# A two-stream transformer with a routed expert layer: eight of eighteen tiles normalised and routed inside the expert rounds, and gates spread through device memory

### What is the reference?

```python
h = concatenate([tok(x), txt(x_txt)], axis=1)
h = h + attn(_layernorm(h))
h = h + ffn(_layernorm(h))

def ffn(x, ...):
    shared_out = _swiglu(xf @ shared_gate_up.T) @ shared_down.T
    affinity = jax.nn.sigmoid(xf @ gate_w.T)
    _, sel = jax.lax.top_k(affinity + expert_bias, 3)
    sel_aff = jnp.take_along_axis(affinity, sel, axis=1)
    gating = sel_aff / (sel_aff.sum(axis=-1, keepdims=True) + 1e-09)
    combined = jnp.einsum('td,efd->tef', xf, expert_gate_up)
    expert_out = jnp.einsum('tef,edf->ted', _swiglu(combined), expert_down)
    sel_out = jnp.take_along_axis(expert_out, sel[:, :, None], axis=1)
    return shared_out + jnp.einsum('tk,tkd->td', gating, sel_out)
```

### What was edited?

Three of the six groups (ten tiles) are normalised, transposed and multiplied by the routing weights ahead of the experts. The other three only get their attention output added there; their moments, normalisation, transposes, logits and high and low parts are done within rounds 8 to 19, and their routing in rounds 20 to 26. For the logits of these tiles ScalarE loads the sigmoid's table and then silu's again, in round 19. The first chunk still spreads its gates by the select matmul. For the five others the gates are transposed, written to device memory, and each expert's row is read back into all 128 partitions, into a ring of eight buffers in SBUF, so these rounds have no select matmul. VectorE multiplies silu by the gate first, then by the up product. The last chunk has 336 columns. The loop is gone: all 102 rounds are written out. The down product waits for its low part only at its third matmul.

```diff
+LAST_CHUNK = T0 + TXT_TOKENS - (CHUNKS - 1) * CHUNK
...
-ROUTE_STEPS = {**{r: [(1, r - 1)] for r in range(1, 9)}, 9: [(2, 0)], 10: [(2, 1)], 11: [(2, 2), (2, 3)], 12: [(2, 4)],
-               13: [(2, 5), (2, 6)], 14: [(2, 7)]}
-GATE_STEPS = {10: 1, 12: 2, 15: 3, 16: 4, 17: 5}
+LATE_BANKS = {2: 2, 3: 3, 4: 4, 5: 5}
+
+
+ROUTE_STEPS = {**{r: [(1, r - 1)] for r in range(1, 8)}, **{r: [(2, r - 20)] for r in range(20, 27)}}
+
+
+GATE_STEPS = {9: 1, 10: 3, 27: 2, 28: 4, 29: 5}
+LATE_GATE_BANK = 5
+
+
+STATS_STEPS = {8: 3, 9: 4, 10: 5}
+APPLY_STEPS = {10: 3, 11: 4, 12: 5}
+TURN_STEPS = {12: 3, 14: 4, 16: 5}
+LATE_BANK, LATE_LOGITS = 7, 18
+GATE_ORDER = list(GATE_STEPS.values())
+RING = 8
...
-ROUND = 2 * (E + 1)
-ROUNDS = CHUNKS // 2
+ROUNDS = CHUNKS * (E + 1)
 LAG = 4
-HEAD = 20
 
 LOW_STEPS = {7: (0, 1), 8: (2,), 9: (3,), 10: (4, 5), 11: (6,), 12: (7, 8), 14: (9, 10), 15: (11, 12)}
 
 
-def expert_steps(engine, step):
-
-    for r in range(HEAD):
-        step(0, r)
-    with engine.Fori(0, ROUNDS - 1) as c:
-        for r in range(HEAD, ROUND + HEAD):
-            step(c, r)
-    for r in range(HEAD, ROUND + LAG):
-        step(ROUNDS - 1, r)
-
-
-def taken(c, r):
-
-    return r < ROUND or not isinstance(c, int)
+def expert_steps(step):
+
+    for r in range(ROUNDS + LAG):
+        step(r)
+
+
+def columns(r):
+
+    return LAST_CHUNK if r // (E + 1) == CHUNKS - 1 else CHUNK
...
+        gate_rows = v_all[:].rearrange("p b d -> p (b d)")[0:E, 0:(CHUNKS - 1) * CHUNK]
+        gate_dram = nc.dram_tensor("gate_rows", (E, (CHUNKS - 1) * CHUNK), F32, kind="Internal").ap()
+        after_probs = probsT[:].rearrange("p a b k -> p (a b k)")
+        in_ctx = COLS // CHUNK
+        gate_ring = [ctxT[:, k * CHUNK:(k + 1) * CHUNK] if k < in_ctx else
+                     after_probs[:, (k - in_ctx) * CHUNK:(k - in_ctx + 1) * CHUNK] for k in range(RING)]
...
-            with sp.Fori(0, CHUNKS) as c:
-                sp.wait_ge(final_sb, c + 2)
-                sp.dma_start(out[bass.ds(c * CHUNK, CHUNK), :].rearrange("(t p) d -> p t d", p=P),
-                             x_tok[:, bass.ds(c * CHUNK_TILES, CHUNK_TILES), :]).then_inc(s_out, 16)
+
+            def send_gate(n, e):
+
+                sp.wait_ge(hg_sb, n * (E + 1) + (e - RING + 2) if e >= RING else (n - 1) * (E + 1) + (e + RING + 2))
+                cols = slice((n - 1) * CHUNK, n * CHUNK)
+                sp.dma_start(gate_ring[e % RING], gate_dram[e:e + 1, cols].broadcast_to([P, CHUNK])
+                             ).then_inc(s_ring[e % RING], 16)
+
+            def store_chunk(n):
+
+                sp.wait_ge(final_sb, n + 2)
+                sp.dma_start(out[n * CHUNK:(n + 1) * CHUNK, :].rearrange("(t p) d -> p t d", p=P),
+                             x_tok[:, n * CHUNK_TILES:(n + 1) * CHUNK_TILES, :]).then_inc(s_out, 16)
+
+            for n in range(1, CHUNKS):
+                sp.wait_ge(s_grow[n], 16)
+                for e in range(E):
+                    send_gate(n, e)
+                    if e == 12:
+                        store_chunk(n - 1)
+            store_chunk(CHUNKS - 1)
...
+            def low_part(r):
+                if r < ROUNDS:
+                    pool.wait_ge(hghi_sb, r + 1)
                     if r >= 2:
-                        pool.wait_ge(d_psum, c * ROUND + (r - 1))
-                    nc.gpsimd.tensor_tensor(hg_lo[:, r % 2, :], hg_t[:, r % 2, :], hg_hi[:, r % 2, :].bitcast(F32),
+                        pool.wait_ge(d_psum, r - 1)
+                    n = columns(r)
+                    nc.gpsimd.tensor_tensor(hg_lo[:, r % 2, 0:n], hg_t[:, r % 2, 0:n], hg_hi[:, r % 2, 0:n].bitcast(F32),
                                             ALU.subtract).then_inc(hglo_sb, 1)
-
-            expert_steps(pool, low_part)
+                if r in STATS_STEPS:
+                    out_root(STATS_STEPS[r])
+                if r - 3 in TURN_STEPS:
+                    low_tokens(TURN_STEPS[r - 3])
+
+            expert_steps(low_part)
...
             for g in range(1, OUT_EARLY):
                 norm_out(OUT_GROUPS[g], base + NA + g + 2, OUT_BANKS[g])
-            for g in range(OUT_EARLY):
-                high_part(g)
+            high_part(0)
             affinities(0)
+            high_part(1)
             affinities(1)
-            for g in range(OUT_EARLY, NO):
-                norm_out(OUT_GROUPS[g], base + NA + g + 2, OUT_BANKS[g])
-            affinities(2)
-            for g in range(OUT_EARLY, NO):
-                high_part(g)
-            nc.scalar.activation(table_carrier[:], eps_t[0:1, 0:1], ACT.Silu)
-            def take_gates(g):
-                act.wait_ge(gT_psum, g + 1)
-                nc.scalar.activation(gateT[0:2 * E, group_cols(OUT_GROUPS[g])],
-                                     ps[0:2 * E, GATE_BANK, 0:OUT_GROUPS[g][1] * P], ACT.Copy).then_inc(gT_sb, 1)
-
-            def expert_act(c, r):
-                if taken(c, r):
-                    act.wait_ge(g_psum, c * ROUND + (r + 1))
+            high_part(2)
+
+            def silu_table():
+
+                nc.scalar.activation(table_carrier[:], eps_t[0:1, 0:1], ACT.Silu)
+
+            silu_table()
+
+            def take_first_gates():
+                act.wait_ge(gT_psum, 1)
+                nc.scalar.activation(gateT[0:2 * E, 0:CHUNK], ps[0:2 * E, GATE_BANK, 0:CHUNK], ACT.Copy
+                                     ).then_inc(gT_sb, 1)
+
+            def take_gates(n):
+                bank = GATE_BANK if n in GATE_ORDER[:2] else LATE_GATE_BANK
+                act.wait_ge(gT_psum, GATE_ORDER.index(n) + 2)
+                nc.scalar.activation(gate_rows[:, (n - 1) * CHUNK:n * CHUNK], ps[0:E, bank, 0:CHUNK], ACT.Copy
+                                     ).then_inc(gT_sb, 1)
+
+            def keep_gates(n):
+
+                s = slice((n - 1) * CHUNK, n * CHUNK)
+                act.wait_ge(gT_sb, GATE_ORDER.index(n) + 2)
+                act.dma_start(gate_dram[:, s], gate_rows[:, s]).then_inc(s_grow[n], 16)
+
+            def expert_act(r):
+                if r < ROUNDS:
+                    n = columns(r)
+                    act.wait_ge(g_psum, r + 1)
                     if r >= 2:
-                        act.wait_ge(su_sb, c * ROUND + (r - 1))
-                    nc.scalar.activation(silu_t[:, r % 2, :], ps[:, r % 2, 0:CHUNK], ACT.Silu).then_inc(silu_sb, 1)
-                    if isinstance(c, int) and c == 0 and r == 1:
-                        take_gates(0)
-                if r >= 1 and taken(c, r - 1):
-                    j = r - 1
-                    act.wait_ge(hg_sb, c * ROUND + (j + 1))
+                        act.wait_ge(su_sb, r - 1)
+                    nc.scalar.activation(silu_t[:, r % 2, 0:n], ps[:, r % 2, 0:n], ACT.Silu).then_inc(silu_sb, 1)
+                    if r == 1:
+                        take_first_gates()
+                if 1 <= r <= ROUNDS:
+                    j, n = r - 1, columns(r - 1)
+                    act.wait_ge(hg_sb, j + 1)
                     if j >= 2:
-                        act.wait_ge(d_psum, c * ROUND + (j - 1))
-                    nc.scalar.activation(hg_hi[:, j % 2, :], hg_t[:, j % 2, :], ACT.Copy).then_inc(hghi_sb, 1)
-                if isinstance(c, int) and c == 0 and r - 1 in GATE_STEPS:
+                        act.wait_ge(d_psum, j - 1)
+                    nc.scalar.activation(hg_hi[:, j % 2, 0:n], hg_t[:, j % 2, 0:n], ACT.Copy).then_inc(hghi_sb, 1)
+                if r - 2 in GATE_STEPS:
+                    keep_gates(GATE_STEPS[r - 2])
+                if r - 1 in GATE_STEPS:
                     take_gates(GATE_STEPS[r - 1])
+                if r - 2 in TURN_STEPS:
+                    high_part(TURN_STEPS[r - 2])
+                if r - 1 in TURN_STEPS:
+                    g = TURN_STEPS[r - 1]
+                    norm_out(OUT_GROUPS[g], base + NA + g + 2, LATE_BANK)
+                if r == LATE_LOGITS + 1:
+                    affinities(2)
+                    silu_table()
                 if r >= 3 and (r - 3) % (E + 1) == E:
                     k = (r - 3) // (E + 1)
-                    act.wait_ge(d_psum, c * ROUND + (k + 1) * (E + 1))
+                    act.wait_ge(d_psum, (k + 1) * (E + 1))
                     nc.scalar.activation(oT_t[:], ps[:, 6 + k % 2, 0:CHUNK], ACT.Copy).then_inc(oT_sb, 1)
 
-            expert_steps(act, expert_act)
+            expert_steps(expert_act)
...
-            for g in range(OUT_EARLY, NO):
+            def project_late(g):
+
                 pe.wait_ge(gated_sb, g + 1)
                 t0, nt = OUT_GROUPS[g]
                 project_tokens(jw[:, 4 * D:5 * D], uT, t0, nt, LATE_BANKS[g]).then_inc(wo_psum, 1)
-            for g in range(1, OUT_EARLY):
-                norm_transpose(pe, OUT_GROUPS[g], base + NG + g + 1, OUT_BANKS[g])
+
+            project_late(2)
+            project_late(3)
+            norm_transpose(pe, OUT_GROUPS[1], base + NG + 2, OUT_BANKS[1])
             pe.wait_ge(s_gate, 16)
```

(220 more changed lines are left out.)

19 lines of the change are left out of this document (6 added, 13 removed).

### What did one profiled run look like?

One profiled execution on the slowest core, in us unless ns is written; L12 is line 12 of the kernel. 1 busy time (PEld: TensorE's weight loads), 2 busy tenths in 40 slices (PEclk: granted clock), 3 DMA queues, 4 the chain that ended last, 5 costly groups with the idle time before them and its releaser, 6 DMA issues.

```text
span 622.6 us, 13974 instructions
## 1 busy us (share of the span) xinstructions
PE 549.7 (88%) x4892; PEld 447.0 (72%) x4892; DVE 418.8 (67%) x1143; ACT 281.1 (45%) x545; POOL 325.8 (52%) x350
## 2 busy tenths in 40 slices
PE   0469999998989999999969899867989999999996
PEld 0247767775867667776724676656979999999995
DVE  2766767686767776786672488875976666666663
ACT  3215454445334363445222566634455555555543
POOL 6738145831577054932530559753545555555553
PEclk9979999999999999999979899966999999999999
DMA  8200001000100001000100012100000000000000
GB/s 260 73 2 15 2 6 48 13 0 4 44 4 12 0 5 45 0 0 0 51 1 1 1 40 78 52 1 0 2 1 15 1 14 1 13 0 13 0 14 13
DMA packets 12036, 13.10 MB, mean 21 GB/s; under 512 B 2417, under 2 KB 10049, under 8 KB 11874
## 3 DMA queue, kind: packets, MB, share of 16 engines
q1 hardware_dynamic: 10242, 10.64, 5.7%
q10 hardware_dynamic: 1440, 1.40, 0.8%
q0 software_dynamic: 320, 0.63, 0.3%
HBM read 11.48 MB, written 1.18 MB: 20 GB/s over the span
## 4 chain that ended last, share of the span: by engine, by line
PE 68%; DVE 10%; POOL 9%; issue 8%; ACT 4%; DMA 0%; POOLq 0%; DVEq 0%; SPq 0%; ACTq 0%
PE ps L1347 8%; PE ps L1349 8%; PE ps L1348 8%; PE ps L475 6%; PE ps L1244 6%; PE ps L519 4%; PE ps L1211 3%; PE ps L502 3%; PE ps L1375 2%; PE ps L493 2%; POOL k_exp L659 2%; PE ps L723 2%; POOL x_tok L814 2%; POOL x_tok L792 2%; PE ps L710 2%
## 5 line engine op out<-in xcount | busy, mean ns | idle before, releaser
L912 POOL TENSOR_TENSOR hg_lo<-qT,hg_hi 128x384 fp32r<-128x384 f32 x102 | 103.7, 1016 | 81.9 <-ACT hg_hi L1099 81.0
L659 POOL TENSOR_TENSOR k_exp<-kT,const 128x512 f32<-128x512 f32 x80 | 83.3, 1067 | 60.8 <-PE ps L481 21.0
L1768 DVE TENSOR_TENSOR qT<-qT,ps 128x384 f32<-128x384 f32 x102 | 56.5, 554 | 55.1 <-ACT qT L1091 30.9
L1091 ACT ACTIVATE qT<-ps 128x384 f32<-128x384 f32 x102 | 50.1, 492 | 82.4 <-PE ps L1349 82.4
L1347 PE MATMUL ps<-h_hi,w_lo 128*128 (+1 forms) x204 | 70.6, 346 | 0.0
L1349 PE MATMUL ps<-h_lo,w_hi 128*128 (+1 forms) x204 | 69.5, 341 | 0.0
L1348 PE MATMUL ps<-h_hi,w_hi 128*128 (+1 forms) x204 | 69.3, 340 | 0.0
L702 POOL TENSOR_TENSOR veps<-mv,eps_t 128x3 f32<-128x3 f32 (+2 forms) x36 | 7.6, 210 | 108.4 <-DVE mv L688 108.3
L591 ACT ACTIVATE probsT<-ps 128x512 f32<-128x512 f32 (+2 forms) x58 | 37.4, 645 | 55.7 <-PE ps L502 47.0
L629 DVE TENSOR_REDUCE neg_max<-ps 128x8 f32<-128x512 f32 (+2 forms) x58 | 40.8, 704 | 29.3 <-PE ps L481 21.5
L1778 DVE TENSOR_TENSOR qT<-qT,ps 128x384 f32<-128x384 f32 x96 | 53.3, 555 | 10.3 <-PE ps L1375 1.2
(11 more groups left out here) (198 smaller groups left out, 1247.4 us busy)
## 6 DMA issues: line engine op xcount, KB each, us to landing
w_stage<-in_w_exp SPq DMA_DIRECT2D x17, 192.0 KB, 2.4
w_t<-in_w SPq DMA_DIRECT2D x8, 256.0 KB, 2.6
out_tokens<-x_tok SPq DMA_DIRECT2D x6, 192.0 KB, 2.1
patches<-in_patches SPq DMA_DIRECT2D x1, 1024.0 KB, 9.4
w_qkv_t<-in_w_qkv SPq DMA_DIRECT2D x4, 192.0 KB, 2.3
row<-in_row SPq DMA_DIRECT2D x4, 192.0 KB, 3.3
x_norm<-in_pos SPq DMA_DIRECT2D x1, 576.0 KB, 9.6
masks<-in_masks SPq DMA_DIRECT2D x1, 348.5 KB, 6.2
```

Source lines behind the costliest of these rows:

```text
L659: nc.gpsimd.tensor_tensor(kview(b), kT[:, col:col + MAIN].unsqueeze(1).broadcast_to([P, NH, MAIN]), head_mask.unsqueeze(2).broadcast_to([P ...
L912: nc.gpsimd.tensor_tensor(hg_lo[:, r % 2, :], hg_t[:, r % 2, :], hg_hi[:, r % 2, :].bitcast(F32), ALU.subtract).then_inc(hglo_sb, 1)
L1091: nc.scalar.activation(silu_t[:, r % 2, :], ps[:, r % 2, 0:CHUNK], ACT.Silu).then_inc(silu_sb, 1)
L1768: nc.vector.tensor_tensor((hg_t if shared else su_t)[:, r % 2, :], silu_t[:, r % 2, :], ps[:, 2 + r % 2, 0:CHUNK], ALU.mult).then_inc(su_s ...
```

### How fast was the old version?

| | |
|---|---|
| time, median of 3 runs | 623.11 us (622.58 to 624.44) |
| profiled execution: own time | 624.58 us |
| profiled execution: span of the trace | 622.6 us |
| busy: TensorE, its weight loads, VectorE, ScalarE, GpSimd | 88%, 72%, 67%, 45%, 52% |
| chain that ended last, by engine | TensorE 68%, VectorE 10%, GpSimd 9%, issue 8%, ScalarE 4%, DMA 0% |
| instructions in the trace | 13974 |

### What did the forecast say?

TensorE was taken to bound the kernel from about 428 us to the end. Savings of 14.0, 3.3 and 9.0 us, together 26.3, gave 623.1 - 26.3 + 6.0 = 602.8 us; predicted 602.5 us, range 595 to 613.

### Did it help?

Run time went down by 3.2%.

The changed kernel took 603.51 us (602.90 to 603.71, 4 runs) against 623.04 us (622.58 to 624.44, 4 runs) for the kernel before: ratio 0.9681, 95% interval 0.9664 to 0.9698, so 3.2% faster. The span of its trace is 601.7 us against 622.6 us.

A forecast was written before the change was run, and what follows sets the result against it.

The forecast's parts named there:

- The select matmuls: Last five chunks: gates by DMA remove 16 selects in each, 80 x 0.1745 = 14.0 us less.
- the milder danger: Rounds: silu-gate product, read from SBUF alone, slows the chain to the low part; gives back up to 14 us, near 616 us.
- The narrow last chunk: Last chunk: 384 to 336 columns over 153 matmuls, 3.3 us less.
- The early start: Ahead of the experts: no wait for eight tiles to be normalised and routed, start about 9.0 us earlier.
- What comes back: Inside the rounds: late tiles' logits and transposes, table loads, VectorE's late moments and routing; 6.0 us added.
- The two table loads of ScalarE: Inside the rounds: sigmoid and silu tables, 1.28 us each, partly hidden by a two-deep pipeline; 1.5 us lost.
- VectorE's routing and moments: Inside the rounds: late work on top of two products per round, 1.1 us more than it cost before.
- The logits and transposes of the late tiles: Inside the rounds on TensorE: 16 logit matmuls and 8 transposes near 0.14 us each, 3.4 us.
- The strongest way to a slower kernel: 80 gate rounds: transfers don't overlap, one row per 2.4 us, 50 us more, about 667 us; any slower outcome 0.05.

### Why was the prediction right, and which of its terms were not?

The forecast was 602.5 us (595 to 613) for a kernel that took 603.5 us. It rested on four terms: the experts start 9.0 us earlier, 80 select matmuls go for 14.0 us, a narrower last chunk for 3.3 us, and 6.0 us come back inside the rounds. The sum is right, and two of the four terms are not: the start is 3.1 us too small and what comes back 3.6 us too small. That they nearly cancel is luck.

**The main cause is the shorter round in chunks 2 to 5, together with an earlier start, most of which is given back.** From the output of chunk 1 to that of chunk 5 the kernel took 117.0 us before and 102.2 us after, 14.8 us of the 20.9 us between the spans of the traces. The first expert product came 12.1 us earlier, and chunks 0 and 1 gave 6.3 us of it back. 14.8 + 12.1 - 6.3 = 20.6 us.

**The select matmuls: right in size.** The step took the distance of one matmul, 0.1745 us, from the distance of two output transposes. A chunk of 16 fewer matmuls became 3.1 us shorter (30.09 to 26.99 us) where 2.8 us were forecast. With a select matmul put back in the 64 expert rounds of chunks 2 to 5 the kernel took 613.7 us, 11.4 us more by the ratios to the kernel before, where 64 x 0.1745 = 11.2 us; in the traces 61 of them cost 10.3 us. TensorE runs these rounds without a gap.

**But the count of matmuls was not the whole reason.** The forecast booked the whole 14.0 us for the missing matmul and nothing for the split of the down product's wait, which the same change brings. With the wait for the low part in front of all three down matmuls again the kernel took 614.7 us, 1.9% more, and a chunk 29.12 us. Without the split, taking the matmuls out would have gained 1.0 us a chunk (30.09 to 29.12 us) and not 3.1 us. The forecast had seen that the slack of this chain is small and named it as the milder danger; it did not see that the split is what meets it. With 0.17 us less per round the low part, 1.01 us on GpSimd, ends 0.10 us after TensorE is ready for the down product; the two matmuls that don't need it fill the place. In the kernel before TensorE is never idle between 471.60 and 591.72 us, so there neither the wait at the first down matmul nor the loop, which the change wrote out, shows any cost.

**The narrow last chunk: right.** The two last stretches of the account take 56.9 us before and 48.3 us after. 29 select matmuls at 0.1745 us are 5.1 us of the difference, and TensorE's waits in the last rounds fell from 1.5 to 0.8 us. The other 2.8 us are the 336 columns (3.3 us forecast). This is read from the traces; it was not tried by itself.

**The early start: mis-sized, 9.0 forecast, 12.1 us measured.** The step took the end of the logits of the first ten tiles in the kernel before as the new start. It left out that the work ahead of them was reordered too (the first group is normalised and transposed earlier, with its logits before the last projections). With all eighteen tiles ahead of the rounds again, in the new order, the first product came at 425.8 us and not at 428.0 us: 2.2 us of the 12.1 us are put down to this reordering. Each figure is that of one trace, and six traces with the same code ahead of the rounds have their first product between 414.75 and 417.09 us, the latest one at the lower clock.

**What comes back: mis-sized, 6.0 forecast, 9.6 us measured.** Chunks 0 and 1 take 6.3 us more than before, and should have taken 3.3 us less, the 19 select matmuls that are gone up to the output of chunk 1; that is 9.6 us. The terms of it:

- The two table loads of ScalarE were put at 1.5 us, half hidden. With the late affinities taken by silu, so that no table is loaded, the kernel was 2.7 us faster by the ratios, and the silus on both sides of the loads stood 1.59 us apart and not 4.28 us, 2.7 us less. The pipeline is two rounds deep, that is 3.1 us, but silu and the output copy of chunk 0 stand in ScalarE's queue behind the loads. The Trainium skill, page "ScalarE: Activation LUTs", section "What ACT_TABLE_LOAD costs", gives about 1283 ns for the load and 2.66 us for a whole switch of tables. The trace agrees on the load (1.28 us), but the load starts 0.02 us after the activation before it (ended at 457.92 us), and the next activation starts 0.01 us after the load (459.23 us behind a load from 457.94 us), so here a switch costs 1.3 us.
- VectorE's routing and moments were put at 1.1 us above their cost before. With the routing of the late tiles left out the kernel was 3.5 us faster by the ratios. Chunk 1 was 4.3 us shorter (34.36 to 30.06 us), but over a microsecond of that is TensorE's clock: in rounds 20 and 21 it is at the lower level in the changed kernel and not in the other, and only from round 22 or 23 to round 28 are both at the full clock; there the routing costs 3.0 to 3.6 us. That is its whole price; what it cost before was not measured. The forecast counted VectorE's busy time against the round; what it missed is that the product of silu and gate now has both operands in SBUF and stands still while GpSimd works. With that product reading the up product in PSUM in its stead, the same rounds took 1.1 to 1.5 us less, with the same routing. So over a third of the routing's price is this clash, set off when routing pushes VectorE's product into GpSimd's low part. The forecast had named this product as a danger for every round; in chunks 2 to 5 none of them lasts longer than 0.56 us.
- The logits and transposes of the late tiles were put at 3.4 us. The 16 logit matmuls take 1.7 us from 454.5 us on, and in the three rounds with transposes the silus stand 2.09, 1.98 and 2.09 us apart in place of 1.75 us, 0.9 us more: 2.6 us.
- The clock had no term. Behind the 1.84 us in which TensorE waits for the output copy after the table loads its matmuls run at the lower level until about 465.4 us, where the kernel before has none in chunk 1. Two other traces with the same 1.84 us stay at the full clock there, so this cost is not in every execution.

**The early start as a whole is worth 2.5 to 4 us and not 12.** With the moments, normalisation, transposes and logits of the late eight tiles ahead of round 0 again the kernel took 606.6 us, 3.7 us more by the ratios, 3.1 us by the medians and 2.5 us by the spans of the traces: the start was 9.9 us later, and 7.4 us of it came back in chunks 0 and 1. 7.6 us had been expected of this, and that was wrong as well: it counted 12.1 us for the start, where the new order kept 2.2 us of them, and 4.5 us for the price within the rounds, where 7.4 us were measured.

**The strongest way to a slower kernel, gate transfers that don't overlap, did not come.** A row lands in 3.2 to 3.4 us, longer than the 2.4 us that were put against it, and longer than two rounds; but each is asked for about eight rounds ahead. In the list of waits from 422 us to the end no engine waits for a DMA.

What stays open: with the routing left out chunk 1 is still 3.1 us longer than chunk 2. 2.1 us of that lie in the three rounds with the nine transposes of the gates and waits of 0.4 us before them, but the transposes were not taken out. The terms above are whole prices and not differences to the kernel before, so they need not add up to 9.6 us.

### What carries over to other kernels?

- When work is taken out of the engine that bounds a pipelined round, compute the chain through the other engines for the new, shorter round. If it comes out late by a fraction of an instruction, look for instructions of the bounding engine that don't read the late operand, and place the wait behind them: here that was worth 1.9% of the kernel, and without it the removed matmuls would have gained 1.0 us a chunk in place of 3.1 us.
- Moving work from ahead of a full pipeline into it is a trade, and its price is paid in each engine's queue in order. Price a table load by the whole distance it puts between two instructions of the loop, not by the slack of the buffers alone.
- Compare the granted clock of a stretch before comparing its time between two traces. Here 1.3 us of a difference of 4.3 us in one chunk came from two rounds at the lower clock.

### What did the runs show of the hardware?

VectorE's product of two operands in SBUF and GpSimd's subtraction of two operands in SBUF hold each other up: the one that starts second waits for the first. One place in the timeline of the changed kernel:

```profile
469.54 1.01 POOL L945 TENSOR_TENSOR hg_lo<-qT,hg_hi 128x384 fp32r<-128x384 f32 x1 [1.64 <-ACT hg_hi L1152]
469.55 1.42 DVE L1868 TENSOR_TENSOR qT<-qT,ctxT 128x384 f32<-128x384 f32 x1
...
471.00 0.56 DVE L1874 TENSOR_TENSOR qT<-qT,ps 128x384 f32<-128x384 f32 x1
```

GpSimd starts 0.01 us earlier and ends at 470.55 us; VectorE's product ends 0.42 us after that, 1.42 us in all against 0.56 us when it runs alone. In the other order GpSimd waits:

```profile
472.11 0.56 DVE L1868 TENSOR_TENSOR qT<-qT,probsT 128x384 f32<-128x384 f32 x1
...
472.19 1.34 POOL L945 TENSOR_TENSOR hg_lo<-qT,hg_hi 128x384 fp32r<-128x384 f32 x1 [1.64 <-ACT hg_hi L1152]
```

VectorE starts 0.08 us earlier and keeps its 0.56 us, and the low part lasts 1.34 us in place of 1.01 us. The product with one operand in PSUM keeps its 0.56 us beside GpSimd: in chunk 0 of the same trace one starts at 426.58 us and GpSimd at 426.61 us, and neither is longer.

```profile
426.58 0.56 DVE L1868 TENSOR_TENSOR qT<-qT,ps 128x384 f32<-128x384 f32 x1
...
426.61 1.02 POOL L945 TENSOR_TENSOR hg_lo<-qT,hg_hi 128x384 fp32r<-128x384 f32 x1 [1.48 <-ACT hg_hi L1152]
```

The Trainium skill, page "SBUF — State Buffer", section "Who interferes with whom", states that a VectorE instruction with two SBUF inputs contends with a GpSimd instruction that reads SBUF, and that one with at most one SBUF input does not, outside VectorE's two-port modes. The rows above agree. The same page of the Trainium skill, section "SBUF: two separate sides", states that whichever of the two starts first gets the shared ports for the whole instruction and that the other blocks fully. The order agrees; the wait measured is somewhat shorter, as the product above ends 0.42 us after GpSimd and not 0.56 us. In the steady rounds the clash does not show, because the two nearly take turns: VectorE's product runs from 530.66 to 531.22 us, GpSimd's low part from 531.12 us, and with this overlap of 0.10 us neither is longer.

The granted clock fell around TensorE's gaps, but not at every one. A window of the kernel before, ahead of its rounds (us, busy time of TensorE, its weight loads, VectorE, ScalarE and GpSimd, then the granted clock: 0.50 is the 1.2 GHz level, 1.00 the 2.4 GHz level; then DMA share and GB/s):

```profile
420.00:425.00 5.00, 2.10 (x8) 1.19 (x8) 4.08 (x22) 1.37 (x3) 2.39 (x4) 0.50 0.00 0
```

and two of the changed kernel:

```profile
415.00:420.00 5.00, 3.07 (x19) 2.65 (x18) 4.62 (x24) 2.94 (x7) 2.79 (x3) 1.00 0.02 3
420.00:425.00 5.00, 4.04 (x15) 3.75 (x16) 3.15 (x15) 1.79 (x4) 1.89 (x2) 0.66 0.00 0
```

The changed kernel makes its first two gate and up products at the full clock; then TensorE stands idle for 2.09 us until VectorE has routed the first group, and the matmuls behind the wait are at the lower level until about 424.5 us. The first select matmul comes 5.6 us after the first expert product in both kernels: in the kernel before the products between them ran at the lower level, in the changed one at the full clock, and there the wait took the time that was saved.

The idle time of 1.84 us before the output transposes of chunk 0 shows that such a gap does not always bring the lower level. Behind it the clock is at the lower level until about 465.4 us in the changed kernel (0.66 from 461 to 466 us), and at the full level in the trace with the routing of the late tiles left out and in that with the product reading PSUM (both 1.00 in that window). A difference of a microsecond or two between two such traces can be the clock's.
